# Moving the scatters of edge counts within GpSimd's program of a graph network

### What does this kernel compute?

```python
h = _gat(x, src, dst, We1, ...)      # a: 8 heads x 16
enc = _gat(h, src, dst, We2, ...)    # b: 8 heads x 32
h2 = _gat(enc, src, dst, Wd1, ...)   # c: 8 heads x 16
dec = _gat(h2, src, dst, Wd2, ...)   # d: 8 heads x 64
...
for _ in range(5):                   # layer 2
    h_all = jnp.einsum('nd,ted->nte', h, W) + b
    a = jax.ops.segment_sum(h_all[src, etypes], dst, num_segments=n_nodes)
    h = _gru_cell(a, h, w_ih, w_hh, b_ih, b_hh)
```

### What was edited?

It changes where the 806 scatters stand; their number stays.

- 30 scatters (25 before) stand ahead of the flags instead of behind them. For that the first 39 columns of counts are cast on VectorE within layer 0's loop.
- In attentions a to c, 14, 18 and 14 scatters are put behind the last gather, then 44 (48 before). A wait for the last tile (`tile_out`) that stood ahead of them is dropped. The merge has one and two scatters per block by turns (one before), and 20, 6 and 20 follow it (none before).
- In attention d, 28 stand behind the last gather, then 44, then three per block of the merge, then 36 (before: 48, one per block, 24). Between its gathers 213 are left; before, the program's constants made it 441.

```diff
+        FIRST = 3 * K
...
+                if gi == NGR:
+                    v.tensor_copy(cval[:, 0:FIRST], cmul[:, 0:FIRST]).then_inc(*counted_ready.one())
...
-            v.tensor_copy(cval, cmul).then_inc(*counted_ready.one())
+            v.tensor_copy(cval[:, FIRST:NT], cmul[:, FIRST:NT]).then_inc(*counted_ready.one())
...
-        EARLY, BESIDE, MERGED, LATE = 25, 48, NS, 24
+        EARLY, TAIL, BESIDE = 30, (14, 18, 14, 28), 44
+        PER = [[1 + b % 2 for b in range(NS)]] * 3 + [[3] * NS]
+        AFTER = (20, 6, 20, 36)
+        USED = [TAIL[i] + BESIDE + sum(PER[i]) + AFTER[i] for i in range(4)]
...
         def gpsimd_flags():
+            g.wait_ge(*filled.now())
+            g.wait_ge(counted_ready.sem, 1)
+            scatter_counts(0, EARLY)
             g.wait_ge(*flag0.now())
...
             g.wait_ge(*counted_ready.now())
-            g.wait_ge(*filled.now())
-            scatter_counts(0, EARLY)
...
-            p0, p1 = EARLY + (BESIDE + MERGED) * layer, NT - BESIDE - MERGED - LATE
+            p0, p1 = EARLY + sum(USED[0:layer]), NT - USED[3]
...
-                g.wait_ge(*tile_out.now())
                 s0 = p0 if layer < 3 else p1
-                scatter_counts(s0, s0 + BESIDE)
+                scatter_counts(s0, s0 + TAIL[layer] + BESIDE)
             def gpsimd_merge():
-                s0 = (p0 if layer < 3 else p1) + BESIDE
-                for b in range(NS):
+                s0 = (p0 if layer < 3 else p1) + TAIL[layer] + BESIDE
+                for b, n in enumerate(PER[layer]):
                     g.wait_ge(slot_mm.sem, smm0 + b + 1)
-                    scatter_counts(s0 + b, s0 + b + 1)
-                if layer == 3:
-                    scatter_counts(s0 + NS, NT)
+                    scatter_counts(s0, s0 + n)
+                    s0 += n
+                scatter_counts(s0, s0 + AFTER[layer])
```

### What did one profiled run look like?

How to read it: one execution, slowest core, us unless ns; L and a number is a source line. 1 busy time by engine, 2 the same in 40 slices (tenths; PEclk the granted TensorE clock), 3 DMA queues, 4 the chain that set the end, 5 groups by cost and what they waited for, 6 DMA issues and landing times. The chain is left out here.

```text
span 11141.2 us, 120787 instructions
## 1 busy us (share of the span) xinstructions
PE 6532.8 (59%) x43869; PEld 5626.6 (51%) x43869; DVE 4070.1 (37%) x8535; ACT 2193.9 (20%) x5754; POOL 5734.2 (51%) x5804
## 2 busy tenths in 40 slices
PE   2555545555366665455545666666689999963232
PEld 2444434444255553344434655565478889842222
DVE  4545433333434445233353343333422221223233
ACT  0000002222033331222212333333001110111111
POOL 4555556666666665666656666666410000016665
PEclk7555556676578885667657788788589999965555
DMA  4444442222133330222204444444077778731111
GB/s 131 154 154 143 152 28 54 55 55 46 41 95 99 99 99 10 53 55 55 54 15 125 118 117 119 118 117 112 2 277 293 285 283 340 288 123 23 24 23 23
DMA packets 451607, 1241.94 MB, mean 111 GB/s; under 512 B 157362, under 2 KB 233139, under 8 KB 411041
## 3 DMA queue, kind: packets, MB, share of 16 engines
q1 hardware_dynamic: 213988, 744.49, 19.3%
q0 software_dynamic: 237024, 489.72, 18.0%
HBM read 1096.42 MB, written 137.35 MB: 111 GB/s over the span
## 5 line engine op out<-in xcount | busy, mean ns | idle before, releaser
L1135 PE MATMUL ps<-pool 128*106 128x128 f32 (+2 forms) x19344 | 3003.7, 318 | 1668.3 <-issue 988.6
L1135 PEld LDWEIGHTS ps<-pool 128*106 128x106 f32 (+2 forms) x19344 | 2753.7, 195 | 1880.9 <-issue 1177.1
L1093 ACT ACTIVATE ACC<-ps 72x256 f32 (+1 forms) x2418 | 1012.1, 419 | 2465.4 <-remote 1568.0
L442 POOL DMA_INDIRECT pool<-t,ACC x416 | 392.5, 944 | 2032.7 <-issue 1955.5
L723 POOL DMA_INDIRECT cnt_d<-pool x806 | 984.3, 1221 | 583.2 <-PE ps L1312 217.6
L461 PE MATMUL ps<-pool 128*65 128x128 f32 (+1 forms) x2444 | 564.7, 404 | 1027.0 <-issue 567.8
L1160 POOL DMA_INDIRECT pool<-d_h,srcT_s x806 | 772.7, 959 | 553.2 <-PE ps L1135 243.0
L461 PEld LDWEIGHTS ps<-pool 128*65 128x65 f32 (+1 forms) x2444 | 447.8, 212 | 1135.6 <-issue 683.8
L1160 POOL DMA_INDIRECT pool<-b_h,srcT_s x806 | 762.2, 946 | 414.1 <-issue 212.8
L1160 POOL DMA_INDIRECT pool<-a_h,srcT_s x806 | 777.6, 965 | 382.9 <-issue 231.8
L1160 POOL DMA_INDIRECT pool<-c_h,srcT_s x806 | 762.8, 946 | 394.4 <-issue 231.0
(11 more groups left out here) (261 smaller groups left out, 7562.0 us busy)
## 6 DMA issues: line engine op xcount, KB each, us to landing
ACC<-cnt_d SPq DMA_DIRECT2D x206, 1600.0 KB, 8.4
pool<-cnt_d SPq DMA_DIRECT2D x104, 1600.0 KB, 8.4
cnt_d<-pool SPq DMA_DIRECT2D x31, 3200.0 KB
pool<-key_d SPq DMA_DIRECT2D x62, 832.0 KB
pool<-seg_d SPq DMA_DIRECT2D x204, 64.5 KB
cnt_d<-pool POOLq DMA_INDIRECT x806
pool<-a_h,srcT_s POOLq DMA_INDIRECT x806
pool<-b_h,srcT_s POOLq DMA_INDIRECT x806
```

The source lines that it names most:

```text
L442: g.indirect_dma_start(out=gb[b][:, k, :], out_offset=None, in_=table, in_offset=bass.IndirectOffsetOnAxis(ap=idx[:, c:c + 1], axis=0)).th ...
L1093: a.activation(win[:, 0:NPL, bass.ds(reg, 128)], pl[0].rearrange("p (i c) -> p i c", c=128), ACT.Copy).then_inc(*(tile_out if last else A) ...
L1135: mm = t.matmul(o, gbr[:, tile % RT, M * i:M * i + M], oh, start=True, stop=True)
```

### What were the times without the change?

| what | us |
|---|---|
| median of 3 runs (11147.93 to 11160.11) | 11151.08 |
| profiled execution, its own time | 11142.48 |
| profiled execution, span | 11141.2 |
| TensorE busy in the span | 6532.8 |
| GpSimd busy in the span | 5734.2 |
| of it the 806 scatters of counts | 984.3 |
| gathers of attention a, from first to last start | 1572.9 to 2732.1 |
| of attention b | 2999.9 to 4175.0 |
| of attention c | 4466.2 to 5622.2 |
| of attention d, with scatters between them | 5890.0 to 7783.9 |

### What happened to the run time?

The kernel now needs 1.9% more time.

The changed kernel takes 11369.86 us (median of 8 runs, 11344.48 to 11380.55) against 11154.61 us (8 runs): ratio 1.0188, 95% interval 1.0176 to 1.0199, about 215 us slower. The profiled execution took 11389.65 us, its span is 11388.4 us. Summed over the four attentions, its stretches compare like this with the kernel before (all from the two traces, in us; the slot stage begins with VectorE's clearing of the node sums). The differences add up to some 247 us, 32 more than the medians show, because the traced execution of the changed kernel was longer than its median and that of the kernel before shorter.

What follows compares the result with a forecast made beforehand. Attention d was taken to run on the loop between TensorE, VectorE and ScalarE, so relieving GpSimd gives about 0; front and back, 5 to 10 us each, cancel: 11148 us, range 11115 to 11178.

Steps and rivals of the forecast that it cites:

- The step on attention d: Between attention d's gathers: 228 fewer scatters relieve GpSimd of some 287 us, but it doesn't set the pace: about 0.
- The prediction's rival: In attention d: if GpSimd did set the pace, the 287 us would come off, about 10865 us; one chance in ten.
- At the front: Ahead of attention a: 30 scatters fill a 79.69 us wait; the write of a_d lands 5 to 10 us sooner.
- At the back: After the last merge: the last scatter comes about 22 us later, so the product starts 5 to 10 us later.
- the way named for a slower end: Behind the merges of a to c: scatters overrun next edge scatters, a few us each; steps lose 22 us: about 11185.

### Why was the prediction wrong?

About 11148 us and no change were forecast; it became 1.9% slower.

The main cause is a line of the change for which the prediction has no term, so that it stood at nothing without a reason. The change drops GpSimd's wait for the last tile, so that 58 to 72 scatters of each attention follow its last gather at once. But TensorE and ScalarE still had some 40 tiles to do, and beside an unbroken run of GpSimd's indirect DMAs they all but stop: the stretches from the last gather to the slot stage grew from 175.5 to 494.7 us in sum. With the wait alone put back, they were 177.9 us, and the kernel took 1.0005 of the time before (0.9996 to 1.0015). This loss of 319 us is larger than the net one, since attention d gave back 164 us. Not all of it came back with the wait, either: the scatters then ran beside the slot stages, which took 833.8 instead of 755.4 us.

What stops ScalarE is TensorE's signal. In attention a's tail (the stretch from its last gather to its slot stage), ScalarE took four finished tiles 66.6 us after the last of their matmuls had started, 0.6 us after the last scatter was issued. Over the four tails it stood idle with a finished set waiting for about 329 us, against 14 us before and 10 us with the wait put back. The other way there was no delay: amid the scatters of attention b's tail, ScalarE's stores ended at 4339.96, and TensorE, idle for 15.59 us until then, started at 4340.01.

The step on attention d failed too. It said that GpSimd isn't what sets that pass's pace, since VectorE hardly waited for gathered rows and GpSimd waited for ring slots, and that 228 scatters less would therefore be worth about 0. These waits were read rightly and the conclusion doesn't follow from them: the scatters slowed what the other engines did, and a late signal shows no releaser. The largest wait among the rows on record, 586.8 us of VectorE's that the profile calls "remote", was left unread; at that line VectorE waits for TensorE's transposes. With no scatters between the gathers 48.3 us stayed unnamed, and another 234.0 us ended where the transposes did:

```profile
DVE pool L1010 <- PE ps L1115: 234.0, 39, 12.2
...
DVE pool L1010 <- remote: 48.3, 6, 8.1
```

The gathers of d went from 1893.9 to 1729.7 us. With no scatters between them they took 1457.5 us, and with GpSimd work of the same length but no DMA 1560.3 us; so of some 436 us that the 441 scatters cost, about 103 are GpSimd's time and about 333 the DMAs' effect on the others (the 1893.9 us come from another, slightly faster chip). ScalarE's idle time with a finished set waiting goes the same way: in d about 660 us before, 440 in the changed kernel, 270 without scatters and 20 with GpSimd work in their place. The prediction's rival, that GpSimd's own 287 us would come off, had the right direction and the wrong reason.

At the front, 30 scatters ahead of the flags were to fill a wait of 79.69 us and let the write of the scores land 5 to 10 us sooner. They ran beside layer 0's last groups: VectorE stood for 30.20 us and the flags came 32.6 us later. From the flags on, the write landed 2.3 us sooner (88.27 instead of 90.61 us to the first gather behind it), and attention a began 30.3 us later. On the second chip the two traced kernels with this front reached that point at 1629.3 and 1631.7 us, the two with the old one at 1611.4 and 1618.2 us. No run changes the front alone, so the cause there is read from the timeline and not shown.

At the back, the counts were to be complete about 22 us later, which should make the product begin 5 to 10 us later. From the end of the merge, the first read of counts was issued 23.3 us later (64.8 instead of 41.5 us), and the product began 10.5 us later (77.7 instead of 67.2 us). That the second number nearly held is luck: the product still waited for its table and not for the counts, and the table itself was late, since VectorE's steps of it, otherwise without a break, had gaps of up to 3.57 us beside the scatters. The scatters behind the merges of a to c, the way named for a slower end, cost 16.6, 0 and 22.5 us, less than a tenth of the 414 us by which the stretches that grew did so.

The trace of the kernel before had it. In the stretch ahead of attention a, where 25 scatters and 8 edge scatters follow the flags without a break, TensorE's timeline reads:

```profile
1519.54 0.37 PE L932 MATMUL ps<-pool 64*128 64x128 f32 x1 [2.43 <-issue]
1521.65 0.37 PE L932 MATMUL ps<-pool 64*128 64x128 f32 x1 [1.73 <-issue]
...
1530.75 0.37 PE L932 MATMUL ps<-pool 64*128 64x128 f32 x1 [2.42 <-issue]
1531.45 1.97 PE L932 MATMUL ps<-pool 64*128 64x128 f32 x4 [0.33 <-issue]
```

GpSimd's last one there was issued at 1527.23. The reader should see single matmuls with waits between them that nothing released, which end some 4 us after another engine falls silent.

The Trainium skill, "SBUF — State Buffer", section "Who interferes with whom", states that DMA never contends with a compute engine and that TensorE and ScalarE never wait on anyone there; by it the freed scatters would have cost nothing in the tails. The measured 319 us decide against using it so, whether or not the contention lies at that memory. What makes TensorE's signals late is open. The kind of DMA, its direction and its addresses were varied without effect, and the DMA engines were busy for only 2% of the time in attention a's tail, so their throughput isn't it; but no run separates GpSimd's writing and fetching of descriptors from the DMAs' own semaphore writes.

### What carries over to other kernels?

Idle time of GpSimd isn't free for its indirect DMAs while TensorE has work: fill the stretches in which TensorE waits for something else, and break longer runs with waits for landing, after every four here (a stretch of 108.8 us became 47.4 us; no run made the whole kernel faster this way). Before calling an engine's relief worthless, look at how fast the busy engine runs beside it: compare the pace of the same instructions with and without the neighbour, not only who waited for whom, and take a long wait without a named releaser as a question: had the work that it waited for been done? Price a dropped wait by what it lets start early and what is still running then.

### What did the runs show of the hardware?

Beside an unbroken run of GpSimd's indirect DMAs, one per 1.25 to 1.28 us, TensorE's matmuls came with gaps of 1.03, 1.73, 2.43 and 3.13 us, steps of 0.70 us, and its signals reached ScalarE up to 66.6, 70.8, 71.4 and 75.6 us after the start of the matmul that gave them (attentions a to d); once the scatters had ended, 0.3 us after it where ScalarE was free. ScalarE stood for 42.21 us at a time. The stall was as long beside gathers of 32 bytes and scatters of 2 and 32 bytes; beside GpSimd's iotas it was absent.

Dense gathers do the same without any scatters. In attention d, ScalarE stood idle with a finished set waiting for about 270 us of 1457.5 with gathers alone, and for about 20 us of 1560.3 when iotas set the gathers further apart. In attention a, whose gathers no run changed, it was 620 to 660 us of some 1160 in every run. How much of this idle time costs time there, no run shows.

In the changed kernel the granted clock was 0.50 from 2772 to 2838 us, the lower level of 1.2 GHz, after 0.72 in the 24 us ahead, in which TensorE was busy for 12.5 us. The matmul of 0.37 us is that clock, the gaps are not: one of 1.84 us stands ahead of a matmul that still took 0.27 us.

A pause of 1.44 us after every four scatters, which makes them one per 1.56 us, took the stretch from attention a's last gather to its slot stage from 108.8 to 47.4 us (33.7 in the kernel before). A wait for landing after every eight left attention d's at 133.4 of 151.1 us (61.4 before).
